# First cross attention: the order of the value passes over the array halves, and the place of the context split

### Which function is being tuned?

```python
x = x + L0_xattn(layernorm(x), ctx, ctx, Wq, b_q, Wk, b_k, Wv, b_v, Wo, b_o)   # x (64, 32, 256), ctx (64, 257, 256)

def L0_xattn(q, k, v, Wq, b_q, Wk, b_k, Wv, b_v, Wo, b_o):
    D, H, DH = 256, 16, 16
    B, Tq, _ = q.shape
    Tk = k.shape[1]
    Q = (q @ Wq + b_q).reshape(B, Tq, H, DH)
    K = (k @ Wk + b_k).reshape(B, Tk, H, DH)
    V = (v @ Wv + b_v).reshape(B, Tk, H, DH)
    scores = jnp.einsum('bthd,bshd->bhts', Q, K) / jnp.sqrt(jnp.float32(DH))
    P = jax.nn.softmax(scores, axis=-1)
    out = jnp.einsum('bhts,bshd->bthd', P, V).reshape(B, Tq, D)
    return out @ Wo + b_o
```

### Which lines change?

The loops of the value products are reordered: the column half is now the innermost loop, so successive passes go to different halves; the products summed into each place are the same. The split of the context is moved: on ScalarE the high part is made one batch further ahead (batch t + 3 instead of t + 2 in the turn of batch t), with one more batch split before the loop and one turn taken out of the loop at its end. On VectorE the low part is made for the same batch as before, but ahead of the first two maxima instead of behind them.

```diff
--- before.py
+++ after.py
@@ -1389,10 +1389,10 @@
                         s = s % 2
                         pe.wait_ge(extracted, t + 1)
                         pe.wait_ge(t_copied, t * (FULL + 1) + 2 * (FULL + 1) - 1)
-                        for half in range(2):
-                            for c in range(KT):
-                                g = 2 * c + half
-                                for n in range(FULL):
+                        for c in range(KT):
+                            for n in range(FULL):
+                                for half in range(2):
+                                    g = 2 * c + half
                                     nc.tensor.matmul(ps_o[half * W:(half + 1) * W, c * P:(c + 1) * P], v[s][:, n, g * W:(g + 1) * W],
                                                      probs_t[:, n, g * P:(g + 1) * P], start=(n == 0 and c == 0), stop=False,
                                                      skip_group_check=True)
@@ -1472,6 +1472,7 @@
                     for s in range(2):
                         split_ctx(s, 0, s)
                     take_kv(0, 0)
+                    split_ctx(2, 1, 0)
                     exp(0, 0, range(GROUPS))
 
                     def turn(i, steps):
@@ -1483,12 +1484,13 @@
                                 take_turned(t, n)
                             if k < steps:
                                 exp(nxt, nk, range(2))
-                                if steps == 2:
-                                    split_ctx(i * 2 + (k + 2), i + 1, k)
+                                if not (isinstance(i, int) and i * 2 + k + 3 >= BATCH):
+                                    split_ctx(i * 2 + (k + 3), i + (k + 3) // 2, (k + 1) % 2)
                                 exp(nxt, nk, range(2, GROUPS))
 
-                    with act.Fori(0, BATCH // 2 - 1) as i:
+                    with act.Fori(0, BATCH // 2 - 2) as i:
                         turn(i, 2)
+                    turn(BATCH // 2 - 2, 2)
                     turn(BATCH // 2 - 1, 1)
 
                 @block.vector
@@ -1559,10 +1561,10 @@
                             t, nxt, nk = i * 2 + k, i * 2 + (k + 1), (k + 1) % 2
                             if k < steps:
                                 parts_low(nxt, nk)
+                                if steps == 2:
+                                    split_ctx(i * 2 + (k + 2), k)
                                 maxima(nxt, nk, (0, 1))
                                 invert(nxt, nk, 0)
-                                if steps == 2:
-                                    split_ctx(i * 2 + (k + 2), k)
                                 maxima(nxt, nk, (2, 3))
                             extract(t)
                             if k < steps:
```

### Where does the old version spend its time?

The page is one execution under the profiler, slowest core; times in us unless marked ns, Lnnn a source line. Parts: engine busy times, 40 slices in busy tenths (PEclk is TensorE's granted clock), DMA queues, the critical chain, the costliest instruction groups (busy, mean ns, idle before and its releaser), DMA issues. The chain is left out here.

```text
span 3400.2 us, 63093 instructions
## 1 busy us (share of the span) xinstructions
PE 2862.3 (84%) x20167; PEld 2297.8 (68%) x20167; DVE 2053.6 (60%) x4200; ACT 1683.2 (50%) x3874; POOL 1259.9 (37%) x1245
## 2 busy tenths in 40 slices
PE   5999998653399999489999999997768968887998
PEld 4888887542266666377778787886357727766887
DVE  3676765665533333367777777764288658855776
ACT  3666665330122222166666666674466547643332
POOL 2333434002233333344444444431077517730110
PEclk8999999885699999789999999999889979997999
DMA  1111110001266666412121212110000000000001
GB/s 56 34 34 31 34 31 19 14 2 40 91 197 201 194 202 197 146 46 62 50 62 50 62 50 62 50 51 32 1 1 1 1 0 1 1 1 24 24 23 34
DMA packets 114933, 187.87 MB, mean 55 GB/s; under 512 B 21298, under 2 KB 75892, under 8 KB 114180
## 3 DMA queue, kind: packets, MB, share of 16 engines
q1 hardware_dynamic: 95474, 129.27, 12.1%
q0 software_dynamic: 15360, 48.25, 5.1%
q10 hardware_dynamic: 3986, 8.83, 0.7%
HBM read 147.53 MB, written 38.70 MB: 55 GB/s over the span
## 5 line engine op out<-in xcount | busy, mean ns | idle before, releaser
L2638 POOL TENSOR_TENSOR mamba_scan_inp<-mamba_dtu,mamba_scan_b_all 128x512 f32<-128x512 f32 x256 | 320.0, 1274 | 105.1 <-ACT mamba_scan_b_all L2655 50.7
L2763 DVE TENSOR_TENSOR_SCAN mamba_scan_h<-mamba_scan_dec,mamba_scan_inp 128x512 f32<-128x512 f32 x256 | 298.2, 1208 | 30.5 <-ACT mamba_scan_dec L2662 27.7
L711 POOL DMA_INDIRECT chosen_rows<-table,top_slots x192 | 181.7, 946 | 285.0 <-DVE chosen_y L821 235.0
L1871 PE MATMUL cross_ps_s<-cross_kv_t,cross_q_keys 128*128 128x290 f32 x1536 | 255.2, 308 | 20.1 <-ACT cross_kv_t L2053 15.6
L1871 PEld LDWEIGHTS cross_ps_s<-cross_kv_t,cross_q_keys 128*128 128x128 f32 x1536 | 223.6, 192 | 52.0 <-issue 22.2
L1318 POOL TENSOR_TENSOR cross_in_probs<-cross_in_probs,cross_in_row 128x514 f32<-128x514 f32 x128 | 133.6, 1044 | 316.6 <-DVE cross_in_row L1533 316.6
L2077 ACT ACTIVATE cross_probs<-cross_ps_s,cross_row 128x289 f32<-128x289 f32 x256 | 128.5, 502 | 189.9 <-DVE cross_row L2272 189.8
L1905 PE MATMUL cross_ps_z<-cross_probs_t,cross_kv 128*128 128x512 f32 x768 | 219.4, 407 | 1.1
L2662 ACT ACTIVATE mamba_scan_dec<-mamba_dt,mamba_decay 128x496 f32<-128x496 f32 x256 | 173.2, 679 | 80.9 <-DVE mamba_scan_h L2763 80.9
L361 PE MATMUL moe_experts_pair<-moe_experts_x,moe_experts_wgu 128*128 128x512 f32 x816 | 199.6, 394 | 15.7 <-POOL moe_experts_wd L337 15.7
L821 DVE TENSOR_SCALAR chosen_y<-chosen_ps_y,chosen_rows 128x256 f32<-128x256 f32 x192 | 81.2, 478 | 208.8 <-PE chosen_ps_y L751 208.8
(11 more groups left out here) (333 smaller groups left out, 7013.6 us busy)
## 6 DMA issues: line engine op xcount, KB each, us to landing
chosen_wgu<-in_L_ffn_up SPq DMA_DIRECT2D x64, 384.0 KB, 3.7
y_rows<-chosen_y SPq DMA_DIRECT2D x64, 384.0 KB, 2.5
cross_in_ctx_t<-in_ctx_t SPq DMA_DIRECT2D x64, 257.0 KB, 2.7
cross_raw<-in_ctx SPq DMA_DIRECT2D x64, 256.0 KB, 2.8
cross_kv_tail<-tail_parts SPq DMA_DIRECT2D x64, 99.0 KB
chosen_wd<-in_L_ffn_down SPq DMA_DIRECT2D x64, 96.0 KB
tail_parts<-cross_latent_parts SPq DMA_DIRECT2D x48, 128.0 KB
moe_experts_wgu<-in_L_ffn_up SPq DMA_DIRECT2D x17, 256.0 KB, 2.6
```

Source lines behind the costliest of these rows:

```text
L711: nc.gpsimd.indirect_dma_start(rows[e % 4][:, r, :], None, table[:, :], bass.IndirectOffsetOnAxis(ap=slots[:, e, r:r + 1], axis=0)).then_i ...
L1871: last = nc.tensor.matmul(ps_s[:, g % 2, 0:COLS], q_keys[a][:, c, s4, g * P:(g + 1) * P], kv_t[s2][b][:, c, :], start=(c == 0 and a + b == 0),
L2638: nc.gpsimd.tensor_tensor(inp[c][:, :], dtu[:, c, q * NQ:(q + 1) * NQ], b_all[s][:, :], ALU.mult).then_inc(fed, 1)
L2763: v.tensor_tensor_scan(h[s][c][:, :], dec[c % 2][:, :], inp[c][:, :], 0.0, ALU.mult, ALU.add).then_inc(scanned, 1)
```

### How long did it take before?

| | us |
|---|---|
| median of 3 runs | 3395.26 |
| lowest and highest run | 3394.12, 3400.7 |
| profiled execution, its own time | 3402.02 |
| its span in the trace | 3400.2 |
| TensorE matmul busy in the span | 2862.3 (84%) |
| VectorE, ScalarE, GpSimd busy | 2053.6, 1683.2, 1259.9 |
| the stretch 100 to 500 us, all in this loop: TensorE busy per 100 us | 93.7 to 94.2, at the full granted clock |

### Faster or slower?

New time over old: 0.9851, so faster.

The changed kernel takes 3348.02 us (median of 4 runs, 3346.26 to 3350.97) against 3397.08 us for the kernel before: a ratio of 0.9851 with a 95% interval of 0.9839 to 0.9864, 49 us less. The span of its trace is 3345.1 us, 55 us shorter.

What follows compares the result with a forecast made beforehand. The prediction took TensorE to set the pace in the 64-batch loop: 62 x (0.48 us wait + 0.67 us value passes) = 71 us, less 5 us for the other chain, 3395 - 66 = 3329 us, range 3315 to 3353 us.

Steps and rivals of the forecast that it cites:

- the wait that is taken away: TensorE's 0.48 us a batch in front of the key pass, for VectorE's low context part, would be gone.
- the passes that overlap: Value passes with column halves in turn would take 43 us less over 64 batches, 0.67 us each, on TensorE.
- the maxima that come free of the subtraction: VectorE's maxima stood behind the low-part subtraction and come free with its move, so most of the gain should stay.
- TensorE set the pace before: In the batch loop of the first cross attention TensorE sets the pace, at full clock, its only wait 0.48 us.
- the subtraction would fit VectorE's gap: VectorE idles 0.89 us before the first two maxima; the low-part subtraction, as short as 0.69 us alone, should fit there.
- whichever gap the subtraction falls into: Whichever VectorE gap takes the subtraction, the 0.48 us in front of the key pass are gone.
- The reason given: The moved subtraction is a batch ahead of the key pass that reads it, so the 0.48 us go.
- the later stage that served as the model: A later stage (L1960), same shape and count with halves in turn: 59.4 us busy instead of 102.4 us.
- the tight chain over the second normalisation: GpSimd's second normalisation ends 311.47 us, transposes reading it start 311.78 us; little slack, so 5 us taken off.
- the 71 us of both terms: 62 x (0.48 + 0.67) us: the wait in front of the key pass plus the value passes' saving.
- The strongest case for slower: Subtraction keeps 1.33 us, delays first maxima; halves yield nothing: 0.85 us a batch more, 3448 us; slower given 0.03.

### Why was the prediction right in the time and wrong in two sizes and in what set the pace?

The time was forecast as 3329 us, 3315 to 3353 us, faster; it is 3348.02 us. The direction was right, and so were the wait that is taken away, the passes that overlap and the maxima that come free of the subtraction; what set the pace was not. The gain was 49 us of the 66 us forecast.

**Main cause of the gain.** VectorE's subtraction for the low part of the context stood between the first scores and VectorE's maxima over the second scores, and making ScalarE's high part one batch further ahead took it out of that way. Before, the subtraction waited 0.34 us for ScalarE's high part and then took 1.33 us beside GpSimd's normalisation, and the second maxima came behind it, 3.93 us after the first scores (308.68 - 304.75). After, they follow the second scores, 3.09 us after the first (305.39 - 302.30). That is the whole 0.84 us of a batch: the rest, from the second maxima over ScalarE's exponentials, GpSimd's second normalisation and VectorE's low query and key parts to the next first scores, takes 4.11 us in both kernels. The two stretches form a closed loop that set the batch time, and in the kernel before it did not go through the value passes. With the value passes shortened alone, the first stretch stayed at 3.93 us and the batch at 8.04 us, and TensorE's wait in front of the key pass grew from 0.48 to 0.95 us. With the split moved alone that stretch took 3.57 us and the kernel 0.9952 of the time before (17 us less); with both, 3.09 us and 0.9851 (49 us less). The value passes lie between the first and second scores on TensorE; they are worth some 32 us, but only where the split has been moved and the second maxima wait for the second scores.

Two other ways lead from the subtraction to the next first scores. The one over the key parts had time to spare: ScalarE's high key parts ended at 311.40 us (310.56 + 0.84) and VectorE began the low ones at 311.67 us, behind its low query part. TensorE's own, from the key pass over the value projection and the transposes, came close: 312.79 - 308.81 = 3.98 us before, and 309.32 - 305.39 = 3.93 us in the changed kernel with the second normalisation cut to about half its columns. That leaves it an estimated 0.05 us to spare. No run shortened the normalisation in the kernel before, so this ranking is read from its trace.

**That TensorE set the pace before** was wrong, and this step failed. TensorE was busy 94% of the stretch, and still its one short wait belonged to a loop in which VectorE's subtraction and GpSimd's normalisation held the batch. By luck both parts were made together, and so the sum came out near. In a sum of separate parts the value passes would have been credited with a gain, while alone they made the kernel slower, 1.0062.

**That the wait in front of the key pass would go**, 0.48 us a batch: right. It is gone in the changed kernel. That the subtraction would fit VectorE's gap at about 0.69 us: right, it takes 0.68 us. That the wait goes whichever gap the subtraction falls into held too: with VectorE's part left in its old place, and the rest of the change made, the wait is gone and the ratio is 0.9858. The reason given, that the subtraction is then a batch ahead of its reader, was wrong: only ScalarE's high part is. The subtraction ends 2.63 us ahead of the key pass in the changed kernel (305.29 - 302.66), and 0.06 us ahead of it in the old place.

**That the value passes would save 0.67 us a batch** was mis-sized; they save 0.50 us. The forecast took the difference of the busy times of two groups of 1024 passes, 102.4 and 59.4 us, and divided it by 64. But passes overlap, and the busy time of a burst holds one full pass (median 0.273 us in both groups) and then only steps. In the later stage that served as the model the bursts are four times as long, as this row of TensorE's timeline before shows:

```profile
1510.22 3.71 PE L1960 MATMUL cross_ps_x<-cross_z_t,cross_wv 128*64 128x128 f32 x64
```

That is (3.71 - 0.273) / 63 = 0.055 us a step. In this stage a burst has 16 passes: (1.58 - 0.273) / 15 = 0.087 us a step before and (1.09 - 0.273) / 15 = 0.054 us after. The step of the model was right, and the one full pass of each burst was counted a quarter as often. It should have read 15 x (0.087 - 0.055) = 0.48 us, and so 0.17 to 0.19 us x 62 = 11 to 12 us less gain.

**That the tight chain over the second normalisation would cost 5 us** was too little, though it was the right chain. The first scores follow that normalisation's end by 1.31 us in the changed kernel (309.50 - 308.19) and already did by 1.32 us in the kernel before (312.79 - 311.47). The forecast read a slack of 0.31 us at the transposes; the first scores, which also need VectorE's low parts, had none. In sum 0.14 us a batch came back, 0.14 x 62 = 9 us; that is what the batch's 0.84 us leaves of 0.98 us. By itself, the way from the key pass to the next first scores takes TensorE 4.21 us (309.50 - 305.29) instead of 3.98 us, 0.23 us more; the difference of 0.09 us was saved elsewhere in the batch. GpSimd holds VectorE's low query part there. When VectorE's sum over the heads was taken from ahead of that part (0.63 us), the part started earlier, took 1.27 instead of 0.90 us, and the time did not move (0.9861). When the normalisation was cut to about half its columns, leaving the others out, it took 0.62 us, the batch fell from 7.20 to 6.99 us and the ratio to 0.9814. That run shortens two ways at once, the data that the transposes wait for and the time that VectorE is held. In it the first scores start 0.38 us behind the end of VectorE's low key part (309.32 - 308.94), in the changed kernel and the kernel before only 0.24 and 0.25 us: VectorE no longer holds them. What each of the two shares is worth was not separated.

In round numbers: the 71 us of both terms, less 11 us for the value passes, less 9 us for the chain, is 51 us, and 49 us were measured. As the 9 us are the remainder of the batch, this checks the batch against the whole time and not each term.

The strongest case for slower, a subtraction that keeps its 1.33 us in its new place, did not come: it took 0.68 us. GpSimd ends a small copy 0.1 us into it and is then idle until its next normalisation, 2.65 us.

The Trainium skill, page "SBUF — State Buffer", section "Who interferes with whom", says that a VectorE instruction with two inputs in SBUF contends with a GpSimd instruction that reads SBUF, that the port pair they share is an exclusive lock, and that the order of issue decides which of them blocks the other. The traces agree in both directions: the subtraction is 1.33 us long when it starts 0.26 us behind a normalisation and 0.67 us when it starts 0.16 us ahead of one, and then the normalisation grows from 1.04 to 1.41 us.

### What carries over to other kernels?

An engine that is busy 94% of a stretch need not set its pace: follow the wait that is left around to where it closes, and ask of each shortened piece whether that loop runs through it, since a piece off the loop only turns into more waiting. Cut the batch at one event and compare the pieces before and after: the piece that kept its length (here 4.11 us) is the part of the loop that the change left alone. Size a burst of overlapping passes from one burst (first pass plus steps), never from the busy time of a group with bursts of another length. Where VectorE's two-input work met GpSimd's here, starting VectorE's part earlier bought nothing as long as GpSimd's instruction came first (0.9861 against 0.9851); shortening the one that holds did (0.9814).

### What did the hardware show unexpectedly?

Passes that took TensorE less time made the kernel slower. With the value passes reordered and the split left in its old place, TensorE idled 0.95 us in a batch of 8.04 us instead of 0.48 us, and the granted clock of the stretch fell from 1.00 to between 0.91 and 0.93, that is from 2.4 GHz all through to 1.2 GHz for a part of it. In a batch with a part at the lower clock the passes behind the wait took 2.46 and 2.39 us instead of 1.71 and 1.58 us, and the whole kernel took 22 us more. Six transposes in each wait, whose results nothing reads, brought the clock back to 1.00 and the time back to that of the kernel before (1.0006). The Trainium skill, page "TensorE: Matmul & The Clock Gate", section "What's actually happening", says that "the default state is throttled, and activity releases the throttle"; the clock of these two runs, 0.91 to 0.93 with the wait empty and 1.00 with it filled, agrees with it.
